# A mixture-of-experts block on one core: the first expert projection as three products of rounded parts

## The edit

The weights of the first projection and its input are each split into a float32r part and the float32r residue, and each projection becomes three accumulating float32r products (high by high, high by low, low by high) in place of one in float32. VectorE splits the weights, one expert in each of the steps 0 to 7 of the last head, and computes the residue of `h4` after ScalarE's copy. The router multiplies both parts of `h4`, in float32, so it has 16 products instead of 8 for a batch. The new buffers lie over ones that are no longer in use; `h4` of batch 1 and the rounded weights lie over key buffers.

```diff
...
-        wos = sb("wos", [128, PAIRS, D])
-        wqs = sb("wqs", [128, H * DK])
+        wos, h4lo = over("wos", [128, PAIRS, D], "h4lo", [128, S])
+        wqs, h4hi = over("wqs", [128, H * DK], "h4hi", [128, S])
...
-        W13T = sb("W13T", [128, E, 2 * FFN])
+        W13T, W13L = over("W13T", [128, E, 2 * FFN], "W13L", [128, E, 2 * FFN])
...
-        HT = [late[:, 2, :], late[:, 3, :]]
+
+        W13H = QHL
+        HH = [h4hi[:, :], KK[0][:, :]]
+        HL = [h4lo[:, :], KL[0][:, :]]
...
-                    act.activation(HT[n][:, c * CH:(c + 1) * CH], XP[:, :], ACT.Copy, scale=lns[:, 1:2]).then_inc(s["h4Tc"], 1)
+                    act.activation(HH[n][:, c * CH:(c + 1) * CH], XP[:, :], ACT.Copy, scale=lns[:, 1:2]).then_inc(s["h4Tc"], 1)
...
+                if kind == "h4":
+                    own = slice(c * CH, (c + 1) * CH)
+                    dve.wait_ge(s["h4Tc"], 2 * n + c + 1)
+                    dve.scalar_tensor_tensor(out=HL[n][:, own], in0=XP[:, :], scalar=lns[:, 1:2], in1=HH[n][:, own].bitcast(F32),
+                                             op0=ALU.mult, op1=ALU.subtract).then_inc(s["h4L"], 1)
...
+                    if J == HEADS - 1 and step < E:
+                        if step == 0:
+                            dve.wait_ge(s["rawld"], 32)
+                        link(dve.tensor_copy(W13H[:, step, :], W13T[:, step, :]))
+                        tt(W13L[:, step, :], W13T[:, step, :], W13H[:, step, :].bitcast(F32), ALU.subtract).then_inc(s["wl"], 1)
...
-                    pe.wait_ge(s["h4Tc"], 2 * n + 2)
+                    pe.wait_ge(s["h4L"], 2 * n + 2)
                     for t in range(NT):
-                        ins = mm(XP[:, t * E:(t + 1) * E], HT[n][:, t * 128:(t + 1) * 128], gates[:, :], start=True, stop=True)
+                        for h in (HH[n], HL[n]):
+                            ins = mm(XP[:, t * E:(t + 1) * E], h[:, t * 128:(t + 1) * 128].bitcast(F32), gates[:, :],
+                                     start=(h is HH[n]), stop=(h is not HH[n]))
...
-                    pe.wait_ge(s["h4Tc"], 2 * n + c + 1)
+                    pe.wait_ge(s["h4L"], 2 * n + c + 1)
...
-                    if b and n == b * E * 4:
-                        pe.wait_ge(s["h4Tc"], 2 * b + 2)
-                    mm(SC[:, t % 2, 0, :], W13T[:, e, f * 128:(f + 1) * 128], HT[b][:, c * CH:(c + 1) * CH], start=True, stop=True)
-                    mm(SC[:, t % 2, 1, :], W13T[:, e, FFN + f * 128:FFN + (f + 1) * 128], HT[b][:, c * CH:(c + 1) * CH],
-                       start=True, stop=True).then_inc(s["up"], 1)
+                    if n % (E * 4) == 0:
+                        pe.wait_ge(s["h4L"], 2 * b + 2)
+                    if b == 0 and t == 0:
+                        pe.wait_ge(s["wl"], e + 1)
+                    tok = slice(c * CH, (c + 1) * CH)
+                    for k in range(2):
+                        col = slice(k * FFN + f * 128, k * FFN + (f + 1) * 128)
+                        o = SC[:, t % 2, k, :]
+                        mm(o, W13H[:, e, col], HH[b][:, tok], start=True, stop=False)
+                        mm(o, W13H[:, e, col], HL[b][:, tok], start=False, stop=False)
+                        ins = mm(o, W13L[:, e, col], HH[b][:, tok], start=False, stop=True)
+                    ins.then_inc(s["up"], 1)
...
```

More of the change, by code:

```diff
@@ L128, in sb, with over @@
             return ctx.enter_context(nc.sbuf_tensor(name, shape, dt))
+        def over(name, shape, upper, wide):
+            with nc.sbuf_tensor(name, shape, F32) as x:
+                pass
+            return x, sb(upper, wide, F32R)
         def ps(name, shape):
@@ L244, in build @@
             ksz ks kT kTa kTd ktz kz1 qsj ta qta m2 m2red qsm tb qtb main2 exp2 tri2 pv2 ov ovt ao aoT aoTc
-            wo2 h2b h4T h4Tc lg lgx lx rt wf up silu g down acc1 acc2 y out""".split()
+            wo2 h2b h4T h4Tc h4L wl lg lgx lx rt wf up silu g down acc1 acc2 y out""".split()
         s = {n: sem("s_" + n) for n in names}
```

## What the kernel has to compute

```python
x = x + ga * attn(layernorm(x) * (1 + ca) + sa, Wq, bq, Wk, bk, Wv, bv, Wo, bo)
h = layernorm(x) * (1 + cb) + sb
x = x + gb * ffn(h)
# inside ffn, after its causal attention (16 heads of 8, 4 key/value heads):
    h = _rmsnorm(x, ln2_w).reshape(-1, HID)            # HID = 128
    logits = jnp.einsum('th,eh->te', h, gate_w)        # 8 experts
    topw, topi = jax.lax.top_k(softmax(logits), 2)     # weights made to sum to 1, the rest 0: wfull
    for e in range(E):
        w1, w3 = w13[e, :FFN], w13[e, FFN:]            # FFN = 256
        g = jax.nn.silu(h @ w1.T) * (h @ w3.T)
        out = out + jnp.einsum('tf,hf->th', g, w2[e]) * wfull[:, e:e + 1]
    return x + out
```

## Baseline

| what | value |
|---|---|
| median of 3 runs | 1267.98 us (1266.4 to 1269.69) |
| profiled execution: time, span | 1267.21 us, 1265.5 us |
| granted TensorE clock, mean | 0.975 |
| busy: PE, DVE, ACT, POOL | 1186.7, 777.5, 602.5, 623.4 us |
| 1040 to 1060 us (last head): PE, DVE busy | 16.92, 3.34 of 20 us |
| 1200 to 1240 us (experts): PE, DVE, ACT busy | 40.00, 20.62, 8.96 of 40 us |

### Its profile

One profiled execution on the slowest core, in us unless ns is written; L12 is line 12 of the kernel. 1 busy time (PEld: TensorE's weight loads), 2 busy tenths in 40 slices (PEclk: granted clock), 3 DMA queues, 4 the chain that ended last, 5 costly groups with the idle time before them and its releaser, 6 DMA issues.

```text
span 1265.5 us, 17968 instructions
## 1 busy us (share of the span) xinstructions
PE 1186.7 (94%) x6664; PEld 639.3 (51%) x6664; DVE 777.5 (61%) x1372; ACT 602.5 (48%) x874; POOL 623.4 (49%) x457
## 2 busy tenths in 40 slices
PE   5899999999999999999999778899999998999897
PEld 3454444445544454454545344555555553665564
DVE  6666666656665576565666356767777670455455
ACT  2245655444654456544456514466666556432121
POOL 1388887768986789887789800221122112000000
PEclk9699999999999999999999879999999999999999
DMA  6000000000000000000000000000000000000000
GB/s 190 1 2 1 2 1 2 1 1 1 1 1 1 2 1 1 1 2 1 2 1 2 1 0 1 1 1 1 1 2 1 2 1 1 1 1 7 10 2 17
DMA packets 9334, 8.33 MB, mean 7 GB/s; under 512 B 3104, under 2 KB 8736, under 8 KB 8992
## 3 DMA queue, kind: packets, MB, share of 16 engines
q1 hardware_dynamic: 9248, 7.19, 1.9%
HBM read 6.01 MB, written 1.05 MB: 6 GB/s over the span
## 4 chain that ended last, share of the span: by engine, by line
PE 83%; DVE 6%; issue 4%; POOL 3%; ACT 2%; DMA 0%; SPq 0%; ACTq 0%; POOLq 0%; DVEq 0%
PE SC L1289 18%; PE PV L1300 17%; PE MX L1263 6%; PE PV L1515 6%; PE MX L1340 6%; PE SC L1541 5%; PE SC L1571 4%; PE SC L1572 4%; PE MX L1582 4%; POOL TS L404 3%; PE XP L1246 2%; PE XP L1307 2%; PE XP L1179 2%; DVE M L925 2%; DVE MC L845 2%
## 5 line engine op out<-in xcount | busy, mean ns | idle before, releaser
L404 POOL TENSOR_TENSOR TS<-TS,P 128x1024 f32<-128x1024 f32 x192 | 457.2, 2381 | 82.9 <-ACT P L514 61.5
L845 DVE TENSOR_REDUCE MC<-MX 128x2 f32<-128x1024 f32 x246 | 301.4, 1225 | 166.6 <-PE MX L1263 162.5
L514 ACT ACTIVATE P<-SC 128x1024 f32<-128x1024 f32 x256 | 249.1, 1023 | 201.5 <-PE SC L1289 199.6
L1300 PE MATMUL PV<-P,V 128*64 128x512 f32 x1024 | 246.4, 602 | 0.0
L1289 PE MATMUL SC<-QHL,KK 64*128 64x512 f32 x1024 | 165.3, 401 | 0.0
L925 DVE TENSOR_REDUCE M<-MX 128x1 f32<-128x512 f32 (+2 forms) x176 | 114.9, 687 | 63.9 <-PE MX L1343 31.2
L418 POOL TENSOR_SCALAR_AFFINE_SELECT P<-P 128x256 f32<-128x256 f32 x64 | 26.1, 408 | 228.6 <-ACT P L672 228.6
L1300 PEld LDWEIGHTS PV<-P,V 128*64 128x64 f32 x1024 | 64.9, 136 | 118.2 <-issue 91.5
L672 ACT ACTIVATE P<-SC 128x1024 f32<-128x1024 f32 (+1 forms) x96 | 88.2, 953 | 74.3 <-PE SC L1541 74.3
L1263 PE MATMUL MX<-KK,QHL 64*128 64x512 f32 x492 | 112.6, 453 | 4.4 <-DVE MC L845 3.5
L1289 PEld LDWEIGHTS SC<-QHL,KK 64*128 64x128 f32 x1024 | 94.2, 186 | 42.6 <-issue 24.8
(11 more groups left out here) (230 smaller groups left out, 1517.5 us busy)
## 6 DMA issues: line engine op xcount, KB each, us to landing
W13T<-in_L_ffn_w SPq DMA_DIRECT2D x1, 2048.0 KB, 8.0
X<-in_L_attn_x SPq DMA_DIRECT2D x2, 512.0 KB, 5.6
W2T<-in_L_ffn_w SPq DMA_DIRECT2D x1, 1024.0 KB, 9.8
MWB<-MR SPq DMA_DIRECT2D x64, 2.0 KB
out<-TS SPq DMA_DIRECT2D x4, 256.0 KB, 2.3
wqs<-in_L_attn_Wq SPq DMA_DIRECT2D x1, 512.0 KB, 4.2
wos<-in_L_attn_Wo SPq DMA_DIRECT2D x1, 512.0 KB, 5.4
AT<-in_L_wmod SPq DMA_DIRECT2D x1, 384.0 KB, 4.5
```

Source lines behind the costliest of these rows:

```text
L404: pool.tensor_tensor(TS[:, U % 2, :], TS[:, U % 2, :], buf1(kt), ALU.add).then_inc(s["sum"], 1)
L514: act.activation(buf1(kt), SCW[:, kt % 2, :], ACT.Exp, scale=DK ** -0.5).then_inc(s["exp"], 1)
L845: dve.tensor_reduce(MC[:, i % 2, :, i // 2], place(T, i), AX_X, ALU.max).then_inc(s["mred"], 1)
L1300: ins = mm(PV[64 * h:64 * h + 64, :], V1[b][:, kt, :], buf1(kt)[:, h * CH:(h + 1) * CH], start=(kt == 0), stop=(kt == NT - 1))
```

## A guess before measuring

The prediction took TensorE to set the pace in the expert stage, with waits for ScalarE's and VectorE's work after the change. Halves -15.7, router +3.4 and residue +1 sum to -11.3 us: forecast 1256.5 us, range 1249 to 1263.

## Timing with the edit

New time over old: 0.9953, so close to no change.

The change takes 1262.12 us (median of 7 runs, 1260.25 to 1266.62) against 1267.52 us before (7 runs); the ratio is 0.9953, interval 0.9937 to 0.9969. That is faster by about 5.4 us; the forecast was 1256.5 us, 11 to 12 us faster.

What follows compares the result with a forecast made beforehand.

Steps and rivals of the forecast that it cites:

- That TensorE paces the experts, and that a product costs 0.23 us with its loads: Expert stage: TensorE sets the pace; six products at 0.23 us make `up` 1.38 us instead of 1.72.
- The rival: Expert products: weight loads stop hiding, each product takes 0.42 us, 51 us on top, about 1320 us; slower was given 0.05.
- That TensorE would then wait for the silu and the product: Expert stage: 1.38 us of the next pair no longer cover about 1.57 us until restart, so the 22 us shrink.
- The size of a half: Expert stage: each half goes from 3.44 to 2.95 us; 32 halves give back 15.7 us.
- The router's extra products: Router: twice the products, 1.69 us more for each batch on TensorE's path, 3.4 us in all.
- that the router costs its products and nothing more: Router: the sum charged only the doubled products, 3.4 us for both batches.
- The residue of h4 beside head 5: Head 5: VectorE's residue of the turned h4 holds the transposed buffer longer and queues between maxima; 1 us, a guess.
- That the weights' split costs nothing: 16 VectorE operations of about 0.69 us, 11 us, fall where VectorE is busy 3.3 of 20 us, so cost nothing.

## Review

### Why the prediction was right in direction and twice too large in size

The main cause of the measured 5.4 us: a half of an expert takes 4.85 us instead of 5.22, because its twelve rounded products take less of TensorE's time than four float32 projections (2.85 us against 3.44). Over the 30 halves (one `down` and two calls of `up` each) away from the router of batch 1 this gave back 12.7 us in the traces. The router's doubled products (1.8 us in each batch) and a stretch at half clock that they brought about (3.2 us) took 6.8 us away again.

- **That TensorE paces the experts, and that a product costs 0.23 us with its loads: right.** Six products in place of two float32 projections of 0.86 us started 0.23 us apart in the new trace too, the first after a `down` excepted. The rival, that weight loads of 0.19 us would stop hiding (1320 us), did not come. By the Trainium skill, TensorE: Matmul & The Clock Gate, section Wait — 56ns, not 53.3ns?, products of 512 columns start 215.7 ns apart at the full clock and 426.7 ns at half of it; the trace has 0.23 and 0.43 us, the first a little above the page.
- **That TensorE would then wait for the silu and the product: right.** The 22 us that the products alone save were forecast to shrink, because 1.38 us of the next `up` no longer cover a chain of 1.57 us. The chain measured 1.57 us, and TensorE stood for about 0.21 us before each `down`, forecast 0.19. With half of the silu left out that stand was gone and the halves went from 4.85 to about 4.64 us: the chain sets the new pace, 0.2 us above what TensorE's own work needs.
- **The size of a half: this term was mis-sized.** Forecast were 2.95 us for the two calls of `up` and the wait, which with the `down` of 1.78 us is 4.73; measured 4.85. The first product after a `down` is followed 0.31 us later by the next, not 0.23, which makes that `up` 1.47 us, and `down` measured 1.81. A gain of 0.37 us for each half instead of 0.49 makes 11.8 us of the 15.7 forecast over 32 halves. In batch 0 some halves gained more (5.66 to 5.02 us), since the small jobs between the experts cover the wait. In all the term was worth 13.5 us: with the router kept at its 8 products the experts took 165.70 us from the first `up` to the last `down`, against 179.17 before.
- **The router's extra products: right.** Forecast 1.69 us for each batch; in batch 0 the router took 3.47 us after the change and 1.68 before, 1.79 more.
- **The step that failed: that the router costs its products and nothing more.** In batch 1 the granted clock fell from 1.00 to 0.59 in the 6 us that held its end and the work behind it. There the router took 0.58 us longer than in batch 0 (4.05 - 3.47), the six products of the next `up` 2.76 us instead of the 1.50 that they took behind a router of 8 products (1.26 more), and a `down` 3.14 instead of 1.78 us (1.36): 3.2 us that stand in no term of the forecast. Three runs show that the length of the row of small products did it. With 8 products instead of 16 the clock stayed at 1.00 and the kernel took 1252.3 us (1.6 us of its gain come from a slow stretch that was missing behind the router of batch 0, too). With the same 16 in two lots the clock stayed at 1.00 and the three halves around them took 2.7 us less. And the kernel before, with nothing changed but a doubled router, got the slow stretch (1.7 us in its trace) and went to 1274.28 us from 1266.34. Over the six traces all seven rows of 16 were followed by the half clock, and one of the six rows of 8.
- **The residue of h4 beside head 5: too dear in the forecast.** VectorE's new operation was put at 1 us, a guess; from ScalarE's first copy of `h4` to the start of the router took 14.03 us before (983.86 to 997.89) and 13.99 after (983.95 to 997.94), so it cost nothing.
- **That the weights' split costs nothing: right.** VectorE's operations for it measured 0.42 us for the copy and mostly 0.69 for the residue, where 0.69 had been put for each. From VectorE's last work on maxima to the first expert product it took 1076.61 - 1043.88 = 32.73 us before and 1078.37 - 1045.67 = 32.70 us after. VectorE's long wait in the last head shrank from 7.70 us, in the first timeline, to 3.14, in the second:

```profile
1051.77 0.26 DVE L940 RECIPROCAL RC<-XP 128x16 f32<-128x16 f32 x1 [7.70 <-PE XP L1522]
```

```profile
1049.64 0.77 DVE L736 TENSOR_TENSOR W13L<-W13T,QHL 128x512 fp32r<-128x512 f32 x1
1053.55 0.26 DVE L949 RECIPROCAL RC<-XP 128x16 f32<-128x16 f32 x1 [3.14 <-PE XP L1543]
```

Set right, the forecast would have been: halves 11.8, less the routers' 3.6, less 3.2 at half clock, is 5.0 us; the medians show 5.4. With the 13.5 us that the term was worth in the traces it is 6.7, where the profiled executions differ by 7.0. That 1262.12 us still lies inside the range of 1249 to 1263 us is in part luck: no term or bound of the forecast allowed for the clock, and the 1 us for the residue, which did not come, made up for some of it.

### What to carry to other kernels

When the pacing engine is made faster, take the next chain's length from the trace and compare it with the work that used to cover it: here 1.57 us against 1.38, so the halves gained 0.37 us where the products alone had promised 0.68. A wait that the trace shows at the weight loads is not yet one of TensorE's products: compare the starts of the products before and behind it, here 0.44 us for a product of 0.23. A long row of products with very few columns can cost more than its own time, here 3.2 us beside 1.8: look at the granted clock behind such a row, and cut the row or place it among large products. When a job on a shared engine is moved to slack, the trace can confirm it by the distance between two fixed events around it.

### What was unexpected of the hardware

TensorE's clock fell without a pause of the engine. In the window from 1124 to 1130 us PE is busy 6.00 of 6 us and the granted clock is 0.59 on average: it starts at 1.00 (2.4 GHz) and from 1125.5 on is 0.50 (1.2 GHz), at the end of and behind a row of 16 float32 products of 8 columns (32 records, a weight load for each). The Trainium skill, TensorE: Matmul & The Clock Gate, section HAM oscillation — how this bites in real kernels, ties the fall to gaps in which TensorE idles; ahead of this fall there is no such gap in the trace, and the measurement decides. The trace has a fall of the other kind as well: TensorE stands 3.99 us between the two batches, and the products behind it follow one another at 0.43 us. What decides in a single case stays open, and so does whether the few columns or the many weight loads of the row matter: 8 products in a row brought no half clock in batch 1 in any run, but in batch 0 the kernel before has a slow stretch behind its 8 (16 PV products in 3.54 us) and the kernel with the shortened router has none (1.85 us).
